# A state-space stage with a new order of its work and its decays applied to narrow operands

### What is the reference?

```python
zxbcdt = layernorm(x) @ W_in                     # gate (1024), x (1024), B (16), C (16), dt (16)
xBC = silu(causal_conv(xBC, 4 taps) + conv_b)
dt = softplus(dt + dt_bias);  dA = exp(dt * -exp(A_log))      # 16 heads of 64
def step(h, inp):
    h = h * dA_t[:, :, None, None] + (dt_t[:, :, None] * x_t)[..., None] * B_t[:, None, None, :]
    return h, einsum('bhpn,bn->bhp', h, C_t)
y = (ys + D_skip * x) * silu(gate)
y = y * rsqrt(mean(y * y) + 1e-5) * norm_w
x = x + y @ W_out
```

### Which lines change?

The order of the stage is rewritten, and so is where the decays are applied. The gate projections go between the convolutions, with a gate buffer for all four chunks, and the last chunk of a block is finished inside its block. The state's decay up to each token is made by narrow matmuls (`grow_sums`) into a bank of its own and multiplied into C (`weigh_c`), so that `from_state` adds into the same PSUM bank as `from_chunk`; the decay to the chunk's end is multiplied into B (`weigh_b`), no longer into dt*x. All spreads are on GpSimd.

```diff
-    order = [("conv", 0), ("out", -1), ("conv", 1), ("conv", 2), ("conv", 3), ("conv", 4), ("cb", 0)]
-    order += [("conv", n) for n in range(5, CONV_TILES)]
-    order += [("gate", 0, 0), ("gate", 0, 1), ("decay", 0)]
...
+    order = [("conv", 0), ("out", -1), ("conv", 1), ("gate", 0, 0), ("conv", 2), ("gate", 1, 0), ("conv", 3),
+             ("cb", 0), ("conv", 4), ("gate", 0, 1), ("conv", 5), ("gate", 1, 1), ("conv", 6), ("gate", 2, 0),
+             ("conv", 7), ("conv", 8), ("gate", 2, 1), ("gate", 3, 0), ("gate", 3, 1),
+             ("out", 0), ("out", 1), None, ("turn", 0), ("out", 2)]
...
@@ gpsimd
+                def spread_la(b, q, p):
+                    pool.wait_ge(seg_done, J * PARTS * b + PARTS * q + p + PRIME)
+                    pool.tensor_tensor(
+                        spread[0][:, :, :], upto[:, :].unsqueeze(1).to_broadcast([P, PART, P]),
+                        la_hi[:, q, p * PART:(p + 1) * PART].bitcast(F32).unsqueeze(2).to_broadcast([P, PART, P]),
+                        ALU.mult).then_inc(high_spread, 1)
...
+                def weigh_b(b, q):
...
+                    pool.tensor_tensor(
+                        tail_b[:, :, :], bc_tok[:, q, B_ROW:B_ROW + 32].unsqueeze(1).to_broadcast([P, SSM_HEADS, 32]),
+                        tail_decay[:, q * SSM_HEADS:(q + 1) * SSM_HEADS].unsqueeze(2).to_broadcast(
+                            [P, SSM_HEADS, 32]), ALU.mult).then_inc(tail_b_made, 1)
...
+                    pool.wait_ge(la_made, b + 1)
+                    spread_la(b, 0, 0)
+                    spread_la(b, 0, 1)
+                    weigh_b(b, 0)
+                    spread_la(b, 0, 2)
+                    spread_la(b, 0, 3)
+                    skip(b, 0)
                     for q in range(J):
...
+                        if q < J - 1:
+                            spread_la(b, q + 1, 0)
+                            spread_la(b, q + 1, 1)
...
+                            spread_la(b, q + 1, 2)
+                            weigh_b(b, q + 1)
+                            spread_la(b, q + 1, 3)
+                            skip(b, q + 1)
+                        gate_rms(b, q)
@@ vector
-                def spread_high(b, p):
...
+                def weigh_c(b, q):
...
+                    dve.tensor_tensor(grown_c[:, :, :], grown[:, :, :],
+                                      c_rows[:, q * P:(q + 1) * P].unsqueeze(1).to_broadcast([P, PART, P]),
+                                      ALU.mult).then_inc(grown_c_made, 1)
...
-                    for h in range(SSM_HEADS):
-                        cols = slice(h * SSM_HEAD, (h + 1) * SSM_HEAD)
-                        i = q * SSM_HEADS + h
-                        last = dve.scalar_tensor_tensor(out=y[:, cols], in0=across[:, cols],
-                                                        scalar=decay[:, 0, i:i + 1], in1=y[:, cols],
-                                                        op0=ALU.mult, op1=ALU.add)
@@ tensor
+                def grow_sums(b, q):
...
+                    for k in range(PART):
+                        for g in range(GROUPS):
+                            h = PART * g + k
+                            last = pe.matmul(grow[32 * g:32 * g + 32, k * P:(k + 1) * P],
+                                             la[:, q, h:h + 1].to_broadcast([P, 32]), upto[:, :],
+                                             start=True, stop=True, tile_position=(0, 32 * g))
...
-                    for n, g in enumerate((0, 2, 1, 3)):
...
-                        last = pe.matmul(across[:, cols], c_rows[rows, q * P:(q + 1) * P], state[rows, :],
-                                         start=True, stop=True, tile_position=(32 * g, 0))
...
+                    for pair in range(2):
+                        for k in range(PART):
+                            for n, g in enumerate((pair, pair + 2)):
...
+                                last = pe.matmul(inside[:, h * SSM_HEAD:(h + 1) * SSM_HEAD], grown_c[rows, k, :],
+                                                 state[rows, k * SSM_HEAD:(k + 1) * SSM_HEAD],
+                                                 start=False, stop=(pair == 1 and k == PART - 1),
+                                                 tile_position=(32 * g, 0))
...
+                    for k in range(PART):
+                        for g in range(GROUPS):
+                            h = PART * g + k
+                            last = pe.matmul(to_add[32 * g:32 * g + 32, k * SSM_HEAD:(k + 1) * SSM_HEAD],
+                                             tail_b[:, h, :], dtx[:, h * SSM_HEAD:(h + 1) * SSM_HEAD],
+                                             start=True, stop=True, tile_position=(0, 32 * g))
...
                     segment(b, 0, 0)
-                    gate_half(b, 0, 1)
-                    rows(b, CONV_TILES - 1)
+                    decays(b)
+                    gate_half(b, 3, 0)
                     segment(b, 0, 1)
-                    from_state(b, 0)
-                    decays(b)
+                    rows(b, 8)
+                    gate_half(b, 3, 1)
                     segment(b, 0, 2)
-                    gate_half(b, 1, 0)
+                    grow_sums(b, 0)
                     segment(b, 0, 3)
...
+                    for q in range(J - 1):
+                        from_chunk(b, q)
+                        segment(b, q + 1, 0)
+                        from_state(b, q)
+                        segment(b, q + 1, 1)
+                        if q:
+                            project(b, q - 1, ("out", q - 1), 0)
+                        segment(b, q + 1, 2)
+                        if q:
+                            project(b, q - 1, ("out", q - 1), 1)
+                        turn_y(b, q)
+                        to_state(b, q)
+                        grow_sums(b, q + 1)
+                        segment(b, q + 1, 3)
```

More of the change, by code:

```diff
@@ L1261, in build_ssm @@
         res = sb("res", [P, 2, C])
-        line = [sb(f"line{k}", [P, TAPS - 1 + BLOCK]) for k in range(2)]
+        work = sb("work", [P, 2 * (TAPS - 1 + 2 * BLOCK)])
+        line = [work[:, k * (TAPS - 1 + BLOCK):(k + 1) * (TAPS - 1 + BLOCK)] for k in range(2)]
+        mixed = [work[:, 2 * (TAPS - 1 + BLOCK) + k * BLOCK:2 * (TAPS - 1 + BLOCK) + (k + 1) * BLOCK] for k in range(2)]
+        mix = work[:, 0:SSM_HEADS * P].rearrange("p (h t) -> p h t", t=P)
         past = sb("past", [P, CONV_TILES, TAPS - 1])
-        mixed = [sb(f"mixed{k}", [P, BLOCK]) for k in range(2)]
         bc = sb("bc", [P, BLOCK])
@@ L1274, in build_ssm @@
         la_lo = sb("la_lo", [P, J, SSM_HEADS], F32R)
-        mix = sb("mix", [P, SSM_HEADS, P])
         cb = sb("cb", [P, J, P])
         dtx = sb("dtx", [P, INNER])
-        tail_x = sb("tail_x", [P, INNER])
-        gate = sb("gate", [P, INNER])
-        y = sb("y", [P, INNER])
+        gate = sb("gate", [P, J, INNER])
+        y = x_tok
         y_hi = sb("y_hi", [P, INNER], F32R)
         y_lo = sb("y_lo", [P, INNER], F32R)
+        tail_b = sb("tail_b", [P, SSM_HEADS, 32])
+        growing = sb("growing", [P, 2, PART * P])
+        grown, grown_c = [growing[:, k, :].rearrange("p (h t) -> p h t", t=P) for k in range(2)]
         state = sb("state", [P, INNER // GROUPS])
-        state_decay = sb("state_decay", [P, J, SSM_HEADS // GROUPS])
         stats = sb("stats", [P, J, 6])
@@ L1293, in build_ssm @@
         gnorm = sb("gnorm", [P, J])
-        stage = [mix[:, 8 * k:8 * k + 8, :].rearrange("p h t -> p (h t)") for k in range(2)] + [dtx, tail_x]
+        stage = [dtx, growing[:, :, :].rearrange("p k n -> p (k n)"), gate[:, J - 2, :], gate[:, J - 1, :]]
         STAGES = len(stage)
@@ L1300, in build_ssm @@
         inside = ctx.enter_context(nc.psum_tensor("ss_inside", [P, INNER], F32))
-        across = ctx.enter_context(nc.psum_tensor("ss_across", [P, INNER], F32))
+        to_add = ctx.enter_context(nc.psum_tensor("ss_to_add", [P, BLOCK], F32))
+        grow = ctx.enter_context(nc.psum_tensor("ss_grow", [P, PART * P], F32))
         PRIME = 16
@@ L1594, in high_u, with open_gate @@
                         act.activation(u_hi[:, j, :], turn_bank(j)[:, :], ACT.Copy).then_inc(uhi_made, 1)
[L1596 to L1602, removed]
+                def open_gate(b, use):
+                    q, half = use
+                    act.wait_ge(gate_done, 2 * J * b + gates.index(use) + 1)
+                    if half == 0:
+                        act.wait_ge(squared, J * b + PRIME)
+                    if q >= J - 2:
+                        act.wait_ge(w_split, len(pieces))
+                    act.activation(gate[:, q, half * 512:(half + 1) * 512],
+                                   proj[at[("gate",) + use] % 2][:, :], ACT.Silu).then_inc(gate_made, 1)
@@ new lines, in seg_to_mix @@
+                def seg_to_mix(b, q, p):
+                    i = PARTS * q + p
+                    act.wait_ge(seg_done, J * PARTS * b + i + 1 + PRIME)
+                    if p == 0:
```

(164 more changed lines are left out.)

252 lines of the change are left out of this document (90 added, 162 removed).

### What did one profiled run look like?

The page is one execution under the profiler, slowest core; times in us unless marked ns, Lnnn a source line. Parts: engine busy times, 40 slices in busy tenths (PEclk is TensorE's granted clock), DMA queues, the critical chain, the costliest instruction groups (busy, mean ns, idle before and its releaser), DMA issues. The chain is left out here.

```text
span 1888.4 us, 24997 instructions
## 1 busy us (share of the span) xinstructions
PE 1700.3 (90%) x8648; PEld 1152.9 (61%) x8648; DVE 1333.1 (71%) x1595; ACT 1013.9 (54%) x1474; POOL 557.4 (30%) x372
## 2 busy tenths in 40 slices
PE   6978999999999998899997589889889888799998
PEld 5743333444444444688886467667767666688886
DVE  5869999999999997343344787787787778243343
ACT  4568998899889874432222643443443533442221
POOL 5652211110001110540111456146056065450110
PEclk9989999999999999899998789989989989899999
DMA  3872221223311300520111400100100100521110
GB/s 108 227 226 61 55 75 46 52 58 105 79 35 52 73 7 29 175 90 26 67 67 55 142 1 23 45 0 22 45 0 22 45 6 22 166 76 67 67 45 23
DMA packets 62200, 122.04 MB, mean 65 GB/s; under 512 B 10896, under 2 KB 11024, under 8 KB 61968
## 3 DMA queue, kind: packets, MB, share of 16 engines
q1 hardware_dynamic: 62096, 120.73, 21.3%
HBM read 93.19 MB, written 27.39 MB: 64 GB/s over the span
## 5 line engine op out<-in xcount | busy, mean ns | idle before, releaser
L691 DVE TENSOR_TENSOR at_sums<-at_sums,at_probs 128x2048 f32<-128x2048 f32 x224 | 540.7, 2414 | 23.4 <-ACT at_probs L657 1.7
L657 ACT ACTIVATE at_probs<-at_lg 128x1024 f32<-128x1024 f32 x431 | 419.5, 1037 | 52.9 <-PE at_lg L773 46.0
L773 PE MATMUL at_lg<-q_stack,k_stack 128*128 128x512 f32 x1024 | 306.9, 418 | 37.3 <-ACT at_probs L657 25.8
L773 PEld LDWEIGHTS at_lg<-q_stack,k_stack 128*128 128x128 f32 x1024 | 176.0, 190 | 212.1 <-ACT at_probs L657 145.6
L1136 PE MATMUL f_gu_ps<-f_u_hi,f_gu_hi 128*128 128x512 f32 x704 | 280.6, 399 | 7.1 <-ACT f_gu_hi L1014 4.1
L1136 PE MATMUL f_gu_ps<-f_u_lo,f_gu_hi 128*128 128x512 f32 x704 | 280.5, 398 | 0.0
L784 PE MATMUL at_pv<-at_probs,v_all 128*32 128x512 f32 x2048 | 246.0, 598 | 0.0
L1075 DVE SCALAR_TENSOR_TENSOR f_h<-f_gu_ps,f_scale,f_act_g 128x512 f32<-128x512 f32 x88 | 66.0, 750 | 204.4 <-ACT f_act_g L1023 204.2
L606 POOL TENSOR_TENSOR at_enc<-at_pv_sb,at_inverse 128x512 f32<-128x512 f32 x15 | 42.5, 2836 | 465.6 <-DMA at_inverse<-den_inverse 465.6
L1023 ACT ACTIVATE f_act_g<-f_gu_ps,f_scale 128x512 f32<-128x512 f32 x88 | 60.6, 689 | 209.1 <-PE f_gu_ps L1136 209.1
L1136 PEld LDWEIGHTS f_gu_ps<-f_u_hi,f_gu_hi 128*128 128x128 f32 x704 | 133.9, 190 | 40.5 <-issue 5.9
(11 more groups left out here) (222 smaller groups left out, 3058.3 us busy)
## 6 DMA issues: line engine op xcount, KB each, us to landing
q_stack<-qk_turned SPq DMA_DIRECT2D x64, 256.0 KB, 5.9
stage<-w_ffn SPq DMA_DIRECT2D x11, 768.0 KB, 7.7
f_stage<-w_ffn SPq DMA_DIRECT2D x11, 512.0 KB, 3.6
qk_turned<-qkv_rot_hi SPq DMA_DIRECT2D x4, 1280.0 KB, 5.0
qk_turned<-qkv_rot_lo SPq DMA_DIRECT2D x4, 1280.0 KB, 8.8
stage<-w_ffn SPq DMA_DIRECT2D x9, 512.0 KB, 3.7
qkv_x<-x SPq DMA_DIRECT2D x16, 256.0 KB, 4.8
k_stack<-qk_turned SPq DMA_DIRECT2D x16, 256.0 KB, 5.6
```

Of the source, the lines that this page charges most:

```text
L657: act.activation(wide, lg[:, low:high + 1, :].rearrange("p h t -> p (h t)"), ACT.Exp, scale=SCALE).then_inc(exp_done, 1)
L691: dve.tensor_tensor(acc[:, :], first, probs[:, k % RING, :], ALU.add).then_inc(added, 1)
L773: last = pe.matmul(lg[:, bank, :], k_stack[:, u % KV_HEADS, s * P:(s + 1) * P], q_stack[u % 2][:, 2 * half + h, :], start=True, stop=True)
```

### How fast was the old version?

| | |
|---|---|
| median of 3 runs | 1892.42 us (1888.05 to 1894.23) |
| the profiled execution's own time | 1890.12 us |
| its span in the trace | 1888.4 us |
| TensorE busy | 1700.3 us, 90% |
| VectorE busy | 1333.1 us, 71% |
| ScalarE busy | 1013.9 us, 54% |
| GpSimd busy | 557.4 us, 30% |

### What did the forecast say?

TensorE was taken to bound the state-space stage. Terms: 51 - 32 + 4 = 23 us slower, less some 5 us where narrow matmuls overlap better, giving 1910 us; likely range 1860 to 1945 us.

### Did it help?

Change in run time: +6.4%.

| | before | after |
|---|---|---|
| median | 1891.2 us (1888.05 to 1894.23, 4 runs) | 2011.56 us (2010.38 to 2013.59, 4 runs) |
| span of the profiled execution | 1888.4 us | 2011.9 us |
| TensorE busy | 1700.3 us | 1810.6 us |
| VectorE busy | 1333.1 us | 1279.1 us |
| GpSimd busy | 557.4 us | 551.0 us |

Ratio 1.0638, 95% interval 1.0617 to 1.0659: 120 us slower, in a stage of four blocks. VectorE lost 54 us of work and this bought nothing; TensorE, which had been the bound, is busy for 110 us more.

A forecast was written before the change was run, and what follows sets the result against it.

The forecast's parts named there:

- TensorE bounds the stage, and what VectorE saves is hidden: State-space stage: TensorE busy 44 of 49 us (convolution part), 77 of 85.5 (chunk part); VectorE's savings gain no time.
- The added narrow work: State's products in narrow pieces, its update and growth sums: about 3.4 us a chunk, 13 a block, 51 us slower.
- The update of the state: TensorE's update of the carried state in each chunk, forecast to go from 0.64 us to 1 to 1.7 us.
- The strongest way to the other side: Narrow matmuls overlap, a chunk gains only 1.5 us, clock stays up: 24 added, 50 away, 1866 us; faster: chance 0.34.
- TensorE gives back a third to a half of its idle time: New order of the stage recovers part of 5 and 8 us idle and 8 us clock: 8 us a block, 32 faster.
- GpSimd's spreads, in pairs ahead of the first chunk: Start of each block: spreads of 2.7 us per quarter chunk stand ahead as pairs, about 1 us a block slower.

### Why was the prediction wrong?

The main cause of the 120 us is TensorE's clock. In a block of the middle of the stage TensorE spends about 72 us at 1.2 GHz where it spent 16. The new order puts all narrow and short work of a chunk in a row: it takes the gate projections out from between, moves the output projection away from its place just ahead of `from_chunk` (the decays of a chunk applied to dt*x, 512 matmuls), and sets a wait for GpSimd in the middle. In the profiled executions the kernel takes 123.5 us more: TensorE is busy 110.3 us more and idle 13.2 us more. Of the 110, the added instructions are about 30: 17.0 us for the growth sums and 13 for the state's products cut small. The other 80, by difference, are work of the same kinds that runs slowly. `from_chunk` is unchanged and went from 66.1 to 108.4 us; `from_state` (what the carried state gives) took 64.3 us where the same small pieces took 37.1 in the old order. Two runs show that what stands ahead of `from_chunk` does much of it. Ten useless matmuls of 512 columns ahead of the last segment sum of twelve chunks took 56 us of this busy time away, their own 31 us left out; three gate projections of each block, put back into the chunk part in that same place, took 46. Both also fill the wait that is there, so they show that wide work in this place keeps the clock up, and not how much of that is the filled wait.

Point by point:

- TensorE bounds the stage, and what VectorE saves is hidden. This held: VectorE's busy time fell by 54 us, and the kernel grew by 120 with TensorE's busy time.
- The added narrow work is 13 us a block, 51 us in all. Over-sized. Cutting the state's products into 64 columns in the kernel before, and nothing else, took 12 us (1902.75 against 1891.0 us), and the growth sums are busy 17.0 us. That is about 30 us, 1.9 a chunk against 3.4. The update of the state cost nothing where 0.4 to 1 us a chunk were put. (The terms as given add up to 3.7 a chunk at their middles, and not 3.4.) The strongest way to the other side had 1.5 us a chunk, and that half of it came near; its other half, a clock that stays up, was the opposite of what happened.
- TensorE gives back a third to a half of its idle time and of the 8 us that the clock takes: 8 us a block less. This is the step that failed, in its part on the clock. It took the gates' move as a gain in order and did not ask what the chunk part is made of once its wide matmuls have left. The idle time that is not for GpSimd's spreads did fall, by 28 us in all. But the clock gave nothing back: a middle block idles 19.0 us against 14.1, and its mean clock is 0.79 against 0.94. The term was 32 us less; TensorE's busy time beyond the added work went up by 80. With the ten useless matmuls, 31 us of work more, the kernel took 42 us less (1969.74 us) and `from_chunk` was back at 67.7 us. With the gate projections in that place it took 1981.14 us, 30 less, and `from_chunk` 69.0 us; there TensorE idled 14.5 us more, since the gates no longer covered waits for ScalarE in the convolution part.
- GpSimd's spreads, in pairs ahead of the first chunk, cost about 1 us a block. The size failed, and the place: TensorE's wait for them grew from 15.1 to 56.4 us, 10 us a block. At the start of a block they are about 2.6 us ahead of the first `from_chunk`, and 3.3 to 3.5 us behind the first `from_state`. About 32 us in all are twelve waits of 2.7 us ahead of the last segment sum of a chunk, where GpSimd's order puts the product of B first, which waits for `to_state` (TensorE's update of the state) of the chunk before. With these two swapped the kernel took 1984.85 us, and 26 us of waits for VectorE's dt*x appeared. With three of four heads left out of every spread it took 1946.69 us. So GpSimd's part, the clock that its waits cost included, is some 65 us; this is rough, as VectorE's work got shorter in that run too and 19 us of waits for spreads remained.

On the clock, the Trainium skill, "TensorE: Matmul & The Clock Gate", section "HAM oscillation — how this bites in real kernels", prices time at the lower clock at 1 - 1.2/2.4 of it. An estimate by that page: of 56 us more in a middle block, 28 us lost, against the 22 us that the rows leave (29.3 busy, less 7.5 added). The rows decide, and part of the slow time was idle anyway. The same page, section "Loop structure matters more than you think", tells that a long DMA wait between matmuls lets the clock fall. Here the wait is for GpSimd, and the trace agrees in kind, with the clock at 0.50 and 7.09 us for `from_chunk` behind a wait of 2.70 us. But the run with the shortened spreads had less idle time in a block than the kernel before (11.5 against 14.1 us) and still a clock of 0.85. So the sum of the waits is not the whole of it here.

What stays open: how much each of waits and narrow work takes of the clock. No run put the output projection back ahead of `from_chunk`, filled the waits with narrow work, or put wide work in and left the wait. The parts do not add up, as most runs changed both, and three of the six were timed once only. What the growth sums would do in the old order was not tried, nor both repairs at once with the first chunk of a block covered too.

### What carries over to other kernels?

Before wide matmuls are moved out of a stretch to fill idle time elsewhere, look at what remains there: narrow matmuls, transposes and waits in a row can run at half the clock, as here, and instructions that the change doesn't touch then take up to twice as long (3.68 to 7.09 us). Price a move with rows from both levels of the clock, and keep wide matmuls between narrow groups. In an in-order engine, an operation that waits for a late result should not stand ahead of one that the critical engine needs next.

### What was not expected of the hardware?

Work added to TensorE made the kernel faster: ten matmuls more in each of twelve chunks, 31 us busy, and 42 us less in time. TensorE ran `from_chunk` and `from_state` for 13 us with hardly a stop, only four wide matmuls among them (1313.5 to 1326.5 us of the changed kernel's span). The granted clock stayed at 0.50 in all of it and rose about 3 us into the row of wide matmuls behind. And in the old order, cutting 8 instructions of 256 columns into 32 of 64 cost the column-grouped product (`to_state`) nothing (12.0 us before, 11.7 after), and the row-grouped one (`from_state`) 13 us on top of 24.
